# Low parts of the weights by TensorE and ACT, high parts by GpSimd, and new orders of the queues

## The chip, the cores and the metric
The kernel runs on one core of one Trainium2 chip. The metric is the device time of one execution in microseconds (us). It was run three times: median 262.05, lowest 261.84, highest 262.38.

## The reference
A block with adaptive layer norms around a diagonal state-space layer (64 complex states) and a feed-forward layer. x has 16 sequences of 256 steps and 256 channels, t is a vector of 256 for each sequence. All is fp32.

```python
mod = t @ Wm + bm
shift_a, scale_a, gate_a, shift_ff, scale_ff, gate_ff = jnp.split(mod, 6, axis=-1)
y_mod = _ln(y) * (1 + scale_a[:, None]) + shift_a[:, None]
a_y = _s5(y_mod, ...)
y = y + gate_a[:, None] * a_y
scale_c, shift_c = jnp.split(t @ Wc + bc, 2, axis=-1)
y_norm = _ln(y) * (1 + scale_c[:, None]) + shift_c[:, None]
y_mod = y_norm * (1 + scale_ff[:, None]) + shift_ff[:, None]
h = jax.nn.gelu(y_mod @ W1 + b1)
return y + gate_ff[:, None] * (h @ W2 + b2)
```

`_s5` scans x_k = Lam_bar x_{k-1} + B_bar u_k over the 256 steps; its output is 2 Re(C x) + D u. Lam_bar = exp(Lam dt) and B_bar = (Lam_bar - 1) / Lam * B. W1 is 256 x 1024, W2 is 1024 x 256.

## The kernel before
**Tiling.** The 16 sequences make 8 groups g of 2 (i = 0, 1). Channels lie on the 128 partitions, time on the columns, so a group is 512 columns. In groups after the first the state layer works on whole groups of 512 columns; in group 0 each sequence is a unit u of its own (256 columns), so unit 2 is group 1.

**Split products.** A product of fp32 accuracy is made of three matmuls (`split_product`, L1055 to L1058) on data in the faster format fp32r: each operand is a high part (the value rounded to fp32r) and a low part (what is left). So the weights B, C, W1 and W2 and the activations u, state, v and h all need a high part (a copy with a cast) and a low part (value less high part). W1 and W2 are handled in four chunks of 128x512 each. W2 is loaded into the buffer `h`, which the gelu writes later.

**Stages of a group.** `stats_of_x`, `rstd_of_x`, `normalise_x` (first norm), `turn_x` (transposes on TensorE), `high_u`, `low_u`, `sum_drive`, `swap_drive`, `rotate_cos` and `rotate_sin`, `make_drive`, `scan`, `swap_scanned`, `back_cos`, `back_sin`, `make_state`, `high_state`, `low_state`, `sum_states`, `add_skip`, `make_y1`, `turn_y1`, `stats_of_y1`, `rstd_of_y1`, second norm, `turn_yn`, `make_v`, `high_v`, `low_v`; then for f = 0 to 7 `f1` (W1), `gelu`, `low_h`, `f2` (W2), and `make_out`.

**Engines.** Each engine runs a list written out by hand, in order; engines meet through semaphores only. Group 0 and most of group 1's first half form a prologue, then loops over k overlap the state layer of group k with the feed-forward layer of group k-2 or k-3.
- SP issues loads and stores (L273 to L320).
- GpSimd (POOL, L322 to L444): the `pow` of the norms (`rstd_of_x` L325, `rstd_of_y1` L350), `normalise_x` from group 1 on (L340), `add_last_bias`, `make_modulation`, and the subtracts for `btl` (L412), `ctl` (L421), `w1l` (`low_w1`, L375) and `w2l` (`low_w2`, L379).
- VectorE (DVE, L446 to L866): statistics, the rotations, scan and states, the low parts of activations, and some thirty steps on single columns of `sc` and on tables of 256 columns that make dt, Lam_bar, the turns (L677 to L789). `step` and `after` order these by the semaphore `own_step`.
- ACT (L868 to L1051): copies out of PSUM, the high parts `w1h` (`high_w1`, L958) and `w2h` (`high_w2`, L962), the sine tables, and the gelu, which it computes twice, into `h` in fp32 (L879) and into `hh` in fp32r (L880, with `h_high`).
- TensorE (PE, L1053 to L1285). `keep_busy` (L1152) issues four products of zeros.

**Waits that the change touches.** A product of W1 writes one of two banks of `ps_h` and waits for the high part of the gelu two products back:

```python
def f1(g, f):
    i = NF * g + f
    ...
    if i >= 2:
        pe.wait_ge(h_high, i - 1)
```

`gelu(g, f)` waits for `low_h` and `f2` of four steps back, since `h` and `hh` have four slots. `rstd_of_x(u)` waits for the statistics of all sequences up to unit u (`stats_a_made`), `rstd_of_y1(u)` likewise.

Of the kernel before, what the change touches and what calls it, by code (L numbers as in the profile page):

```python
# [11 lines left out]
P = 128  # L12
# [19 lines left out]
def cond_seq_kernel(nc, pk_in, bt_in, cab_in, wall_in, xr_in, xt_in, w1_in, w2_in, out):  # L32
# [25 lines left out]
    with ExitStack() as ctx:  # L58
# [78 lines left out]
        hh, hl = sb("hh", [P, HS, GT], F32R), sb("hl", [P, HS, GT], F32R)  # L137

# [78 lines left out]
        f1_done = sem("f1_done")  # L217
        h_high = sem("h_high")
# [7 lines left out]
        VEC_CONSTS, POOL_CONSTS, MOD_STEPS = 9, 3, 6  # L226
# [96 lines left out]
        def _(pool):  # L323
# [64 lines left out]
            def make_modulation():  # L388
# [47 lines left out]
            rstd_of_y1(2)  # L436
            add_last_bias(0, 1)
            for k in range(3, NG + 2):
                add_last_bias(k - 2, 0)
                rstd_of_x(k + 1)  # L440
                normalise_x(k, 0)
                add_last_bias(k - 2, 1)
                normalise_x(k, 1)
                rstd_of_y1(k)  # L444

        @block.vector  # L446
        def _(dve):
# [228 lines left out]
            dve.wait_ge(pk_loaded, 16)  # L676
            step('rest', dve.tensor_scalar(c(1), vec(V_LS), E_REST, 1.0, ALU.mult, ALU.add))  # L677
            step('lr2', dve.tensor_tensor(c(15), lr, lr, ALU.mult))
            after('lr2')
            step('norm', dve.scalar_tensor_tensor(out=c(16), in0=li, scalar=li, in1=c(15), op0=ALU.mult, op1=ALU.add))  # L680
            after('norm')
            step('inv', dve.reciprocal(c(17), c(16)))
# [3 lines left out]
            after('inv')  # L686
            step('il_r', dve.tensor_tensor(c(18), lr, c(17), ALU.mult))
            after('dt')
            step('angle', dve.tensor_tensor(c(5), li, c(2), ALU.mult))
            stats_of_x(0, 0)  # L690
            after('angle')
            step('turn_up', dve.tensor_scalar(c(6), c(5), INV_TWO_PI, ROUND_TO_256TH, ALU.mult, ALU.add))
            after('il_r')
            step('il_rs', dve.tensor_tensor(c(20), c(18), sign[:, :], ALU.mult))
            after('inv')
            step('il_i', dve.tensor_tensor(c(19), li, c(17), ALU.mult))
            after('turn_up')
# [632 lines left out]
```

## Time and profile before

| | |
|---|---|
| median of three runs | 262.05 us |
| the profiled execution | 262.02 us |
| its span, first to last instruction | 260.2 us |
| mean granted clock of TensorE | 0.974 of 2.4 GHz |
| busy: TensorE / VectorE / ACT / GpSimd | 96% / 76% / 69% / 37% of the span |
| chain that ended last: TensorE / VectorE | 86% / 10% |

Busy shares are averages over a prologue and a long steady part with different limits; the rows below are therefore read by stretch. Times in rows count from the span's start. A row of the timeline has start, length, engine, line, operation, output and inputs, and how many instructions are merged; instructions of VectorE, ACT and TensorE overlap the next by a little, so what one costs in a row of many is the distance from start to start.

### The profile page before, as it was taken

The page shows a single profiled execution, that of the slowest core. Times are in us where ns is not written, and L with a number is a line of the kernel's source. Part 1 is how long each engine was busy: PE and PEld are TensorE (multiplying, and loading weights), DVE is VectorE, ACT ScalarE, POOL GpSimd, SP SyncE. Part 2 cuts the span into 40 slices and gives each one's busy share as a digit, 9 for nine tenths or more (in the row PEclk, how much of TensorE's full clock was granted, in tenths as well). Part 3 has the DMA queues.
Part 4 walks back from the last instruction along what each step waited for, and adds up shares of the span by engine and source line. Part 5 has one row for each costly group of instructions (what it writes and reads, how often), then busy time and mean ns, then how long its engine had stood idle before and what let it go on. Part 6 is the DMA issues. An engine that isn't in the chain of part 4 may idle for free.

```text
span 260.2 us, 3904 instructions
## 1 busy us (share of the span) xinstructions
PE 250.7 (96%) x1272; PEld 211.0 (81%) x1272; DVE 197.5 (76%) x472; ACT 178.7 (69%) x336; POOL 95.6 (37%) x138
## 2 busy tenths in 40 slices
PE   6898989999999999999999999999999999999994
PEld 5898866888888888888888888888888888887883
DVE  4999899899985989778986898598958784335222
ACT  2289287698758984888488857887589844866430
POOL 2368461977913190309230652147060006000000
PEclk9869599999999999999999999999999999999999
DMA  6999800060020002000100002000200020002002
GB/s 209 418 401 397 337 3 0 4 242 0 3 81 0 0 3 82 1 0 3 48 32 3 0 0 82 4 0 0 83 0 0 0 83 0 1 1 83 0 0 81
DMA packets 9332, 17.45 MB, mean 67 GB/s; under 512 B 864, under 2 KB 5088, under 8 KB 9184
## 3 DMA queue, kind: packets, MB, share of 16 engines
q1 hardware_dynamic: 8880, 16.78, 17.5%
q10 hardware_dynamic: 432, 0.43, 0.5%
q8 instruction: 10, 0.16, 0.3%
q14 instruction: 10, 0.08, 0.1%
HBM read 13.01 MB, written 4.19 MB: 66 GB/s over the span
## 4 chain that ended last, share of the span: by engine, by line
PE 86%; DVE 10%; DMA 1%; issue 1%; ACT 1%; POOL 0%; DVEq 0%; POOLq 0%
PE ps_h L1056 12%; PE ps_h L1058 11%; PE ps_ff L1056 11%; PE ps_h L1057 11%; PE ps_ff L1058 11%; PE ps_ff L1057 11%; PE ps_p L1056 3%; PE ps_p L1099 3%; PE ps_p L1058 3%; PE ps_p L1057 3%; PE ps_q L1148 2%; PE ps_q L1138 2%; DMA pk<-in_pk 1%; DVE stats_a L462 1%; DVE z L530 1%
## 5 line engine op out<-in xcount | busy, mean ns | idle before, releaser
L879 ACT ACTIVATE h<-ps_h,pk 128x512 f32<-128x512 f32 x64 | 44.4, 694 | 53.6 <-PE ps_h L1058 44.2
L609 DVE TENSOR_TENSOR hl<-h,hh 128x512 fp32r<-128x512 f32 x64 | 43.7, 689 | 28.1 <-ACT hh L880 27.3
L1056 PE MATMUL ps_h<-vh,w1l 128*128 128x512 f32 x128 | 51.9, 405 | 0.7 <-DVE vl L603 0.6
L1056 PE MATMUL ps_ff<-hh,w2l 128*128 128x512 f32 x128 | 51.2, 400 | 0.0
L1058 PE MATMUL ps_h<-vh,w1h 128*128 128x512 f32 x128 | 50.4, 394 | 0.0
L1058 PE MATMUL ps_ff<-hh,w2h 128*128 128x512 f32 x128 | 50.3, 393 | 0.0
L1057 PE MATMUL ps_h<-vl,w1h 128*128 128x512 f32 x128 | 50.2, 392 | 0.0
L1057 PE MATMUL ps_ff<-hl,w2h 128*128 128x512 f32 x128 | 49.9, 390 | 0.0
L880 ACT ACTIVATE hh<-ps_h,pk 128x512 fp32r<-128x512 f32 x64 | 44.1, 689 | 0.0
L1056 PEld LDWEIGHTS ps_h<-vh,w1l 128*128 128x128 f32 x128 | 24.1, 188 | 6.2 <-DVE vl L603 1.1
L1058 PEld LDWEIGHTS ps_ff<-hh,w2h 128*128 128x128 f32 x128 | 24.1, 188 | 5.6
L1058 PEld LDWEIGHTS ps_h<-vh,w1h 128*128 128x128 f32 x128 | 24.1, 188 | 5.6
L1057 PEld LDWEIGHTS ps_ff<-hl,w2h 128*128 128x128 f32 x128 | 24.1, 188 | 5.0
L1056 PEld LDWEIGHTS ps_ff<-hh,w2l 128*128 128x128 f32 x128 | 24.1, 188 | 4.6
L1057 PEld LDWEIGHTS ps_h<-vl,w1h 128*128 128x128 f32 x128 | 24.1, 188 | 4.3
L346 POOL TENSOR_SCALAR xn<-xs,neg_a,rstd_a 128x256 f32<-128x256 f32 x28 | 24.9, 896 | 0.8
L357 POOL TENSOR_TENSOR var_b<-mv_b,ln_eps 128x4 f32<-128x4 f32 x7 | 2.1, 299 | 62.1 <-DVE mv_b L584 62.1
L372 POOL TENSOR_SCALAR y<-y,gate_b 128x256 f32<-128x256 f32 x32 | 23.4, 744 | 0.0
L892 ACT ACTIVATE uh<-ps_p,mod 128x256 fp32r<-128x256 f32 x32 | 13.4, 475 | 11.1 <-PE ps_p L1099 6.5
L334 POOL TENSOR_TENSOR var_a<-mv_a,ln_eps 128x4 f32<-128x4 f32 x7 | 3.5, 499 | 46.3 <-DVE mv_a L467 46.3
L1159 PE MATMUL ps_h<-hh 128*128 128x512 f32 x52 | 17.5, 482 | 2.0 <-DVE hh L674 2.0
L904 ACT ACTIVATE skip<-ps_p,skip_shift,skip_scale 128x256 f32<-128x256 f32 x32 | 16.6, 586 | 0.1
(153 smaller groups left out, 467.0 us busy)
## 6 DMA issues: line engine op xcount, KB each, us to landing
y<-in_xt SPq DMA_DIRECT2D x8, 512.0 KB, 12.2
xs<-in_xr SPq DMA_DIRECT2D x7, 512.0 KB, 12.7
out_y<-y SPq DMA_DIRECT2D x14, 256.0 KB, 2.5
wall<-in_wall SPq DMA_DIRECT2D x1, 1280.0 KB, 10.4
w<-in_w SPq DMA_DIRECT2D x2, 512.0 KB, 9.1
h<-in_w SPq DMA_DIRECT2D x2, 512.0 KB, 12.6
wall<-in_wall SPq DMA_DIRECT2D x3, 256.0 KB, 5.7
xs<-in_xr SPq DMA_DIRECT2D x2, 256.0 KB, 3.9
```

The source lines that it names most:

```text
L346: pool.tensor_scalar(xn[:, t, :], x_rows(s, j), neg_a[:, t:t + 1], rstd_a[:, t:t + 1], ALU.add, ALU.mult).then_inc(xn_made, 1)
L372: last = pool.tensor_scalar(y_cols(s, d), y_cols(s, d), of(gate_b2, d, s), 1.0, ALU.add, ALU.mult)
L609: dve.tensor_tensor(hl[:, f % HS, :], h[:, f % HS, :], hh[:, f % HS, :].bitcast(F32), ALU.subtract)\
L879: act.activation(h[:, f % HS, :], ps_h[:, f % 2, :], ACT.Gelu_apprx_tanh, bias=vec(V_B1 + f))
L880: act.activation(hh[:, f % HS, :], ps_h[:, f % 2, :], ACT.Gelu_apprx_tanh, bias=vec(V_B1 + f))\
L892: last = act.activation(uh[:, d, slot(s)], bank(ps_p, s, d), ACT.Copy, scale=of(mod, SCALE_A + d, s))
L904: last = act.activation(skip[:, d, slot(s)], bank(ps_p, s, d), ACT.Identity, scale=of(skip_scale, d, s), bias=of(skip_shift, d, s))
L1056: pe.matmul(dst, wl, ah, start=start, stop=False)
L1057: pe.matmul(dst, wh, al, start=False, stop=False)
L1058: return pe.matmul(dst, wh, ah, start=False, stop=stop)
L1099: last = pe.transpose(bank(ps_p, s, d)[:, j * P:(j + 1) * P], xn[:, tile_of(i, j), d * P:(d + 1) * P], ident[:, :])
L1159: pe.matmul(ps_h[:, 1, :], hh[:, 0, 0:P], hh[:, 0, :], start=True, stop=True)
```

## The change
- TensorE makes the low parts of W1 and W2: `sum_low_w(n)` sums identity x w and minus identity x w_high in a bank of `ps_ff`, and ACT copies them out (`low_w`). `minus_ident` lies in `hh`.
- GpSimd casts the high parts of W1 and W2 (`high_w1`, `high_w2`), where ACT did, and in group 0 the high part of h (`high_h`), where ACT computed the gelu a second time.
- `btl` and `ctl` move from GpSimd to VectorE; ten steps on single columns move from VectorE to GpSimd.
- Four `keep_busy` of thirteen are left out.
- All engines' orders are new, in the prologue and in the loops.

```diff
+        minus_ident = hh[:, 1, 0:P]
...
+            def high_h(f):
+                pool.wait_ge(h_made, f + 1)
+                pool.tensor_copy(hh[:, f % HS, :], h[:, f % HS, :]).then_inc(h_high, 1)
+
+            def high_w1(c):
+                pool.wait_ge(w1_loaded[c // 2], 16)
+                pool.tensor_copy(w1h[:, c], w1[:, c]).then_inc(w1_high, 1)
+
+            def high_w2(c):
+                pair = slice(2 * c, 2 * c + 2)
+                pool.wait_ge(w2_loaded[c // 2], 16)
+                pool.tensor_copy(w2h[:, pair], w2[:, pair]).then_inc(w2_high, 1)
...
+            rstd_of_x(0)
+            rstd_of_x(1)
...
+            high_w1(0)
+            high_w1(1)
...
             rstd_of_x(2)
             normalise_x(1, 0)
+            high_w1(2)
+            high_w1(3)
+            high_w2(0)
+            high_w2(1)
             normalise_x(1, 1)
-            pool.wait_ge(c_high, 1)
-            pool.tensor_tensor(ctl[:, :], ct[:, :], cth[:, :].bitcast(F32), ALU.subtract).then_inc(c_low, 1)
-            low_w1(1)
-            low_w2(0)
+            high_w2(2)
+            rstd_of_y1(0)
             make_modulation()
-            low_w2(1)
-            rstd_of_y1(0)
-            low_w2(2)
             rstd_of_y1(1)
-            low_w2(3)
+            high_w2(3)
+            high_h(0)
             rstd_of_x(3)
             normalise_x(2, 0)
+            high_h(1)
             normalise_x(2, 1)
-            low_w1(2)
-            low_w1(3)
+            high_h(2)
+            high_h(3)
+            rstd_of_y1(2)
+            high_h(4)
+            high_h(5)
+            high_h(6)
+            high_h(7)
             add_last_bias(0, 0)
...
             make_drive(2)
+            scan(2)
             low_v(0, 0)
-            scan(2)
             low_v(0, 1)
             back_cos(2)
-            stats_of_x(2, 1)
             back_sin(2)
             make_state(2)
             high_state(2)
+            stats_of_x(2, 1)
             low_state(2)
-            low_h(0, 0)
             add_skip(1, 0)
             make_y1(1, 0)
             add_skip(1, 1)
-            low_h(0, 1)
+            low_h(0, 0)
             make_y1(1, 1)
...
@@ gelu
-                act.activation(h[:, f % HS, :], ps_h[:, f % 2, :], ACT.Gelu_apprx_tanh, bias=vec(V_B1 + f))
+                if i == NF:
+                    act.wait_ge(h_high, NF)
+                gelu_h = act.activation(h[:, f % HS, :], ps_h[:, f % 2, :], ACT.Gelu_apprx_tanh, bias=vec(V_B1 + f))
+                if g == 0:
+                    gelu_h.then_inc(h_made, 1)
+                    return
...
+            def low_w(n):
+                act.wait_ge(w_summed, n + 1)
+                if n < N_CHUNK:
+                    act.activation(w1l[:, n].rearrange("p k c -> p (k c)"), ps_ff[:, n % 2, :], ACT.Copy).then_inc(w1_low, 1)
...
+            def sum_low_w(n):
+                if n < N_CHUNK:
+                    pe.wait_ge(w1_high, n + 1)
+                    w, wh = w1[:, n], w1h[:, n]
...
+                if n == 0:
+                    pe.wait_ge(bd_made, 1)
+                elif n == 1:
+                    pe.wait_ge(gate_made, 1)
+                elif n <= N_CHUNK + 1:
+                    pe.wait_ge(w1_low, n - 1)
+                else:
+                    pe.wait_ge(w2_low, n - 1 - N_CHUNK)
+                pe.matmul(ps_ff[:, n % 2, :], ident[:, :], w.rearrange("p k c -> p (k c)"), start=True, stop=False)
+                pe.matmul(ps_ff[:, n % 2, :], minus_ident[:, :], wh.rearrange("p k c -> p (k c)"), start=False, stop=True)\
+                  .then_inc(w_summed, 1)
```

TensorE's new order, with `m` for `modulate`, up to the loop:

```
keep_busy 0, 1, 2; m_scale; m_shift; m_gate; turn_x(0,0); m_drive; turn_x(0,1); sum_low_w(0);
sum_drive(0,0); sum_drive(0,1); keep_busy(3); m_rest(0); keep_busy 4, 5; m_rest(1);
sum_low_w 1, 2, 3; sum_states(0,0); m_rest(2); sum_states(0,1); turn_y1(0,0); turn_x(1,0);
m_rest(3); turn_x(1,1); m_rest(4); turn_y1(0,1); sum_low_w(4); sum_drive(1,0); keep_busy(6);
sum_drive(1,1); sum_low_w(5); turn_yn(0,0); keep_busy(7); turn_yn(0,1); sum_low_w(6);
keep_busy(8); sum_low_w(7); f1(0,0); f1(0,1); f1(0,2); sum_states(1,0); f1(0,3);
sum_states(1,1); turn_x(2,0); f1(0,4); turn_x(2,1); turn_y1(1,0); f2(0,0); turn_y1(1,1);
f1(0,5); sum_drive(2,0); sum_drive(2,1); f2(0,1); f1(0,6); f2(0,2)
```

Its loop for k = 3 to 10 begins with f2(k-3,3), f1(k-3,7), turn_yn(k-2,0), f2(k-3,4), turn_yn(k-2,1) and f2(k-3,5) to (k-3,7), and goes on with the states, turns, drives and products of the next group, f1(k-2,0) to f1(k-2,6), interleaved with f2(k-2,0) to (k-2,2).

## Rows read from the trace of the kernel before
**Rows 1.** Busy time by stretch: us, PE, PEld, DVE, ACT, POOL busy, clock, DMA

```profile
42.83:72.36 29.53, 29.45 (x157) 24.95 (x158) 27.36 (x60) 22.62 (x43) 24.16 (x28) 1.00 0.16 55
72.36:99.98 27.62, 27.62 (x146) 23.26 (x145) 22.54 (x50) 21.12 (x40) 10.29 (x15) 1.00 0.06 20
```

**Rows 2.** The chain that ended last: start, us, what

```profile
42.19 0.59 DVE vl L603
42.83 0.50 PE ps_h L1056
```

**Rows 3.** Timeline of TensorE, start of f1(0,2)

```profile
45.94 0.47 PE L1056 MATMUL ps_h<-vh,w1l 128*128 128x512 f32 x1
```

**Rows 4.** Busy time by stretch of the prologue, as rows 1

```profile
11.35:18.20 6.85, 6.61 (x26) 6.13 (x27) 6.78 (x30) 5.06 (x13) 3.06 (x5) 0.51 1.01 412
...
25.00:31.80 6.80, 5.57 (x25) 5.25 (x25) 5.85 (x12) 1.97 (x4) 4.24 (x8) 0.50 0.98 377
...
sum 35.53, PE 31.76 PEld 28.08 DVE 33.95 ACT 23.90 POOL 19.02; mean PE 6.35 PEld 5.62 DVE 6.79 ACT 4.78 POOL 3.80
```

**Rows 5.** Timeline of VectorE around the first states

```profile
22.68 0.83 DVE L556 CAST state_h<-state 128x256 fp32r<-128x256 f32 x1
23.43 1.49 DVE L541 TENSOR_TENSOR back_s<-z_sw,sin_t 128x256 f32<-128x256 f32 x1
24.84 1.51 DVE L561 TENSOR_TENSOR state_l<-state,state_h 128x256 fp32r<-128x256 f32 x1
...
26.73 0.29 DVE L556 CAST state_h<-state 128x256 fp32r<-128x256 f32 x1
...
27.54 0.42 DVE L561 TENSOR_TENSOR state_l<-state,state_h 128x256 fp32r<-128x256 f32 x1
```

**Rows 6.** Timeline of GpSimd in the same stretch

```profile
23.32 1.32 POOL L377 TENSOR_TENSOR w1l<-w,w1h 128x512 fp32r<-128x512 f32 x1
24.60 1.47 POOL L382 TENSOR_TENSOR w2l<-h,w2h 128x512 fp32r<-128x512 f32 x1
```

**Rows 7.** Timeline of VectorE, steps on single columns

```profile
6.66 0.15 DVE L703 SCALAR_TENSOR_TENSOR sc<-sc 128x1 f32<-128x1 f32 x1
6.73 0.15 DVE L706 TENSOR_TENSOR sc<-pk,sc 128x1 f32<-128x1 f32 x1
...
7.00 0.69 DVE L710 SCALAR_TENSOR_TENSOR sc<-sc 128x1 f32<-128x1 f32 x1
...
13.77 0.54 DVE L743 TENSOR_TENSOR sc<-sc 128x1 f32<-128x1 f32 x1
```

**Rows 8.** Line 346 alone: durations in ns, least, median, most

```profile
L346 POOL TENSOR_SCALAR xn<-xs,neg_a,rstd_a x28: 541/710/2019, 17.9 to 179.9; 128x256 f32<-128x256 f32 x28
```

**Rows 9.** Timeline of GpSimd in group 3

```profile
68.20 1.51 POOL L372 TENSOR_SCALAR y<-y,gate_b 128x256 f32<-128x256 f32 x2
```

**Rows 10.** Timeline of VectorE, two casts of the state

```profile
45.73 0.43 DVE L556 CAST state_h<-state 128x512 fp32r<-128x512 f32 x1
...
68.78 0.59 DVE L556 CAST state_h<-state 128x512 fp32r<-128x512 f32 x1
```

**Rows 11.** The chain that ended last, at the full clock

```profile
72.60 0.23 PE ps_h L1057
...
75.60 0.87 PE ps_q L1138 x8
```

**Rows 12.** Timeline of TensorE, the modulation's fp32 products

```profile
18.79 1.85 PE L1164 MATMUL ps_h<-pk,wall 128*128 128x16 f32 x16
```

**Rows 13.** DMA issued from 3.04 us: KB, us from issue to landing

```profile
w<-in_w SPq DMA_DIRECT2D x1, 512.0 KB, 6.5
```

**Rows 14.** Timeline of ACT, the first gelu

```profile
44.53 0.69 ACT L879 ACTIVATE h<-ps_h,pk 128x512 f32<-128x512 f32 x1 [1.03 <-PE ps_h L1058]
```

**Rows 15.** Timeline of GpSimd, norm of group 2

```profile
44.40 0.55 POOL L334 TENSOR_TENSOR var_a<-mv_a,ln_eps 128x4 f32<-128x4 f32 x1 [6.76 <-DVE mv_a L467]
...
46.70 4.21 POOL L346 TENSOR_SCALAR xn<-xs,neg_a,rstd_a 128x256 f32<-128x256 f32 x4
```

More of the change, by code:

```diff
@@ L434, in _ @@
-            low_w1(3)
-            add_last_bias(0, 0)
-            rstd_of_y1(2)
-            add_last_bias(0, 1)
-            for k in range(3, NG + 2):
+            high_h(2)
[5 more added lines that the diff above has]
+            high_h(7)
+            add_last_bias(0, 0)
+            for k in range(3, NG + 3):
+                rstd_of_x(k + 1)
+                add_last_bias(k - 3, 1)
+                normalise_x(k, 0)
+                normalise_x(k, 1)
@@ L676, in _ @@
             dve.wait_ge(pk_loaded, 16)
+            step('lr2', dve.tensor_tensor(c(15), lr, lr, ALU.mult))
             step('rest', dve.tensor_scalar(c(1), vec(V_LS), E_REST, 1.0, ALU.mult, ALU.add))
[L678 to L682, printed above, removed]
             dve.wait_ge(dt_raised, 1)
@@ L701, in _ @@
             step('tf', dve.tensor_scalar(turn_f[:, :], steps[:, :], c(7), None, ALU.mult))
-            after('turn')
-            step('rest_a', dve.scalar_tensor_tensor(out=c(8), in0=c(7), scalar=-TWO_PI_A, in1=c(5), op0=ALU.mult,
-                op1=ALU.add))
-            after('dt')
-            dve.tensor_tensor(c(3), lr, c(2), ALU.mult).then_inc(re_dt_made, 1)
-            after('tf')
-            step('tw', dve.tensor_scalar(turn_w[:, :], turn_f[:, :], ROUND_TO_1, -ROUND_TO_1, ALU.add, ALU.add))
+            stats_of_x(0, 1)
+            normalise_first_x(0)
             after('rest_a')
@@ L711, in _ @@
                 op1=ALU.add))
-            normalise_first_x(0)
-            stats_of_x(0, 1)
+            dve.wait_ge(re_dt_made, 1)
+            step('mag_rest', dve.tensor_scalar(c(13), c(3), E_REST, 1.0, ALU.mult, ALU.add))
             after('rest_b')
@@ L789, in _ @@
                 op1=ALU.add).then_inc(ct_made, 1)
+            scan(1)
+            back_cos(0)
+            back_sin(0)
+            back_cos(1)
             make_state(0)
-            back_cos(1)
+            back_sin(1)
             high_state(0)
-            back_sin(1)
+            dve.wait_ge(c_high, 1)
+            dve.tensor_tensor(ctl[:, :], ct[:, :], cth[:, :].bitcast(F32), ALU.subtract).then_inc(c_low, 1)
             low_state(0)
             make_state(1)
+            add_skip(0, 0)
             high_state(1)
-            add_skip(0, 0)
             low_state(1)
-            make_rest()
             make_y1(0, 0)
@@ L846, in _ @@
                 low_h(k - 3, 5)
-                low_h(k - 3, 6)
-                low_h(k - 3, 7)
+                stats_of_x(k, 1)
                 back_cos(k)
                 back_sin(k)
+                low_h(k - 3, 6)
                 make_state(k)
                 high_state(k)
+                low_h(k - 3, 7)
                 low_state(k)
@@ L1018, in _ @@
             gelu(0, 2)
-            high_w1(3)
             high_u(2, 0)
@@ L1048, in _ @@
                 swap_drive(k, 0)
+                normalise_y1(k - 1, 0)
                 swap_drive(k, 1)
+                normalise_y1(k - 1, 1)
                 gelu(k - 2, 5)
-                normalise_y1(k - 1, 0)
+                gelu(k - 2, 6)
         @block.tensor
```

361 lines of the change are left out of this document (189 added, 172 removed).

## The prediction
> **What bounds the kernel now.** I read the stretches first. From 42.83 us, when the first feed-forward product starts, TensorE is busy without a break: 29.45 of 29.53 us in the first group, 27.62 of 27.62 in the next [rows 1], and the five stretches after it look the same. The chain that ended last crosses from VectorE to TensorE exactly there: the second `vl` at 42.19, then the first product at 42.83 [rows 2]. So the time has two parts: a prologue of 42.83 us, and a fixed amount of matmul work behind it. The change moves both ends of that joint, and nothing behind the first group, where a product waits for nothing in either order: I followed the new steady order with 1.40 us per product and found no input later than its turn.
>
> The first group lost a little already: 29.53 us, less the period of 27.62, less one pair of `sum_states` that this stretch holds more (12 matmuls at about 0.12, 1.43 us), leaves 0.5 us. A part is seen as f1(0,2), which starts at 45.94 where two products of 1.40 from 42.83 end at 45.6 [rows 3].
>
> In the prologue VectorE bounds: busy 33.95 of 35.53 us from 7.3 to 42.83 [rows 4]. The granted clock of TensorE is 0.51 (1.2 GHz) from 11.35 to 18.2 and 0.50 from 25 to 31.8, and full otherwise [rows 4].
>
> **What the change takes off VectorE.** Between 22.7 and 26.3 three VectorE instructions take 0.83, 1.49 and 1.51 us, where the same shapes take 0.29 and 0.42 a little later [rows 5]. Each ends 0.2 to 0.3 us behind the end of a two-input GpSimd subtract, the first behind `ctl`'s, the others behind those of `w1l` and `w2l` that take 1.32 and 1.47 us [rows 6]. That is 0.54 + 1.07 + 1.09 = 2.7 us. Earlier, 0.69 and 0.54 us of two one-column steps, against 0.15, lie under GpSimd's `btl` and `w1l` in the same way: 0.9 us [rows 7]. The change removes these subtracts (TensorE and ACT make the low parts), which can give all 3.6 us. Ten one-column steps go to GpSimd; they start about 0.07 us apart [rows 7], so 0.75 us. `btl` and `ctl` come to VectorE at 0.34 each start to start, 0.7 us back. On paper VectorE's load before the entry falls by 3.65 us.
>
> **What it puts in place.** (1) Eight casts of 128x512 on GpSimd. No row has one. Lower bound 0.54 us, the quickest one-input operation at half the width [rows 8], upper 1.32, the subtract of the same width [rows 6]; I take 1.08, twice that quickest one, the nearest kind. They read SBUF while VectorE works. One-input operations of GpSimd hold VectorE far less than subtracts: beside two that ran from 68.20, the 128x512 cast of the state took 0.59, against 0.43 at 45.73, beside a `pow` of four columns [rows 9, 10]. I charge 0.13 for each one of the ten that lie in the VectorE run before the entry: 1.3 us; bounds 0 and about 4, four casts each holding one instruction for its whole length.
>
> (2) Eight pairs of matmuls, identity x w and minus identity x w_high. The second is of the form that runs in 0.23 [rows 11]. The first is fp32 and 512 wide; the nearest row is the fp32 transposes, eight in 0.87, so 0.11 for 128 columns and 0.44 for 512 [rows 11]. Lower bound 0.23; upper, by the 16-column fp32 matmuls (sixteen in 1.85 us) scaled by columns, over 3 us [rows 12]. I take 0.44 + 0.23 = 0.67, in all 5.4 us, against four `keep_busy` less (16 x 0.23 to 0.3, 3.7 to 4.8 us). The Trainium skill, "FP8 and Floating Point Precision", TensorE Precision Notes, has true fp32 take four passes; by that a pair costs 4 x 0.23 + 0.23 = 1.15 us, an estimate, and the three pairs ahead of `sum_states(0,0)` cost 1.4 us more where TensorE is the last to be ready.
>
> (3) ACT exchanges eight copies of 0.6 us for eight of 0.6 to 0.7 out of PSUM, and makes group 0's gelu once, not twice: eight times 0.59 less. It had slack; 0 on the path. DMA issues do not change; w1's first half lands 6.5 us after its issue at 3.0, about when GpSimd asks for it [rows 13]. The new minus identity and the ten small steps on GpSimd (0.2 to 0.6 each) lie ahead of the pk landing or beside work; k_r2 and k_i2 are ready before `c_tmp` is asked for.
>
> **The new prologue, walked by these durations.** `turns_made` moves from 11.96 to about 13.5, since the tables' steps now stand behind `normalise_first_x` and the modulation; cos and sin are still there by 14.8. sum_low_w(0) stands ahead of sum_drive(0,0) on TensorE: 11.65 to 12.3, or 13 at the half clock; sum_drive(0,0) ends near 14.9, as before. rotate_cos(0,0) starts at 16.35 (16.18 before), low_state(0) ends at 23.05 (26.35 before), sum_states(0,0) has to wait for sum_low_w(3), that is for GpSimd's fourth cast, and starts at 24.5 to 25 (26.50 before). rotate_cos(1,0) comes at 32.8 (35.53 before), and low_v(0,1) ends at about 39.6 to 40.1. With 1.3 us for the held instructions less what falls into waits, f1(0,0) starts near **40.9**: 1.9 us earlier.
>
> **What it takes back in the first group.** f1(g,f) waits for h_high >= 8g + f - 1 (line 1068). In group 0 GpSimd now signals that, and its queue reads high_h(0), rstd_of_x(3), normalise_x(2,0), high_h(1), normalise_x(2,1), high_h(2), high_h(3), rstd_of_y1(2), high_h(4). With T the start of f1(0,0):
> - gelu(0,0) runs from T+1.7 [rows 14], one pass to T+2.4, the cast to T+3.5. f1(0,2) could run at T+2.8: stall 0.7.
> - rstd_of_x(3) needs stats_of_x(2,1), which now stands behind high_state(2) on VectorE and ends at T+3.4 (back_cos, back_sin, state, cast, statistics). It took 44.40 to 46.70, and two normalisations half of 4.21 us [rows 15]; for a VectorE less crowded than then I take 2.2 + 1.6. Then high_h(1) is done at T+8.3. TensorE has done f1(0,2) and sum_states(1,0) by T+5.6: f1(0,3) waits about 2.6 (bounds 1.8 to 3.8).
> - high_h(2) behind normalise_x(2,1): 0 to 1, I take 0.2. high_h(4) behind rstd_of_y1(2), itself behind turn_y1(1,1): 0 to 0.6, I take 0.3.
> Sum 3.8 us, bounds 2.5 and 5.5. Behind gelu, VectorE's low_h and GpSimd are in time for the rest.
>
> **Sum.** The profiled execution took 262.02 us, span 260.2; the median is 262.05, the same. 262.02 - 1.9 + 3.8 - 0.5 (the old loss of the first group, which the new one contains) = **263.4 us**. A tenth is rounding; a change under 0.2% (0.52 us) could not be told from none.
>
> **Rivals.**
> *VectorE's relief wins.* The casts take 0.7 us and hold nobody, TensorE's pairs are covered, so f1(0,0) starts at 39.6, 3.2 earlier; stalls at their lower bound, 2.5. 262.02 - 3.2 + 2.5 - 0.5 = 260.8. It decides from the point at which the entry comes 3.3 us earlier. For it: VectorE's load falls by 3.65. Against it: the walk has VectorE waiting some 2 us for TensorE and ACT. Chance 0.26.
> *The casts hold VectorE as the subtracts did.* From 19 to 27 GpSimd has four casts and two normalisations beside unbroken VectorE work; if three hold one instruction each for 0.65 us more than I charge, the entry is 42.8 and the time 262.02 + 3.8 - 0.5 = 265.3. The cast at 68.78 speaks against it [rows 10], the three held instructions show what a hold looks like [rows 5]. The Trainium skill, "SBUF — State Buffer", Who interferes with whom, has a two-input VectorE instruction and any GpSimd instruction that reads SBUF exclude each other for a whole instruction, whichever comes first; that is this case, and the trace agrees for subtracts (0.42 to 1.51 us) and only partly for one-input operations (0.43 to 0.59). Chance 0.16.
> *The two terms cancel* (entry 2.6 to 3.2 earlier, stalls 3.3): 262.0. Chance 0.12.
> *The forecast*, own range 262.6 to 264.8: 0.46.
> That the edit does nothing is a case only if its parts cancel, as above.
>
> **How the numbers follow.** Faster by over 0.2%: nearly the first rival, 0.26. Within 0.2%: the cancelling case and the forecast's lower edge, 0.17. Slower: the rest, 0.57. The range 260.6 to 265.8 takes in the first rival's value and the hold's; about one in ten lies out on each side (TensorE cold for longer, or the stall's upper bound with the late entry).
>
> **What would show it.** Right: no VectorE instruction of 128x256 over 0.6 us between 19 and 27; f1(0,0) at 40 to 42; a gap of 2 to 4 us on TensorE ahead of f1(0,3), released by a GpSimd cast of `hh`; from the second group on 27.6 us per group. Wrong: no gap there (then the cast comes earlier than its place in the queue lets me think), an entry outside 39 to 43, a steady period other than 27.6, or the clock low in other stretches.

## The result: 266.5 us, 1.6% slower, and the profile after

The median of four runs after the change is 266.5 us (266.35 to 266.74), against 262.2 us for four runs of the kernel before (261.84 to 262.92): ratio 1.0161, with a 95% interval of 1.0137 to 1.0185. A few executions of most kernels below are some per cent longer at a lower granted clock: the ratios leave them out, the medians take them in. The sign is the one forecast, the size is not: 263.4 was forecast, with 265.8 as the upper end. The profiled execution took 266.35 us, its span is 264.3, where 262.02 and 260.2 stood before.

The busy time by stretch shows where TensorE's granted clock was low (the columns are those of [rows 1]):

```profile
9.60:16.20 6.60, 6.24 (x23) 4.74 (x23) 6.53 (x25) 3.50 (x9) 1.61 (x5) 0.51 1.03 423
16.20:50.30 34.10, 29.64 (x164) 22.52 (x163) 31.10 (x74) 23.82 (x46) 20.94 (x35) 1.00 0.47 179
50.30:53.70 3.40, 3.40 (x10) 2.85 (x11) 0.00 (x0) 0.00 (x0) 1.57 (x3) 0.51 0.37 88
53.70:264.00 210.30, 206.37 (x1052) 172.82 (x1051) 151.23 (x327) 145.87 (x271) 67.94 (x100) 1.00 0.08 27
```

Before, the clock was half from 11.35 to 18.2 and again from 25 to 31.8 [rows 4]. Now the second of these stretches is at the full clock, and a new one at half (1.2 GHz) lies inside the first group, from 50.3 to 53.7, where VectorE and ACT do nothing at all.

TensorE's waits in the first group are all of one kind (the engine and line that waited, and for what; us in total, times, longest):

```profile
PE ps_h L1103 <- POOL hh L393: 3.8, 3, 3.1
```

They stand on its timeline as follows. The rows are f1(0,0), f1(0,2), the last product of `sum_states(1,0)`, f1(0,3) with its first four products, the first of `sum_states(1,1)`, and f1(0,6):

```profile
41.71 0.50 PE L1103 MATMUL ps_h<-vh,w1l 128*128 128x512 f32 x1
...
44.90 0.47 PE L1103 MATMUL ps_h<-vh,w1l 128*128 128x512 f32 x1 [0.17 <-POOL hh L393]
45.21 0.40 PE L1104 MATMUL ps_h<-vl,w1h 128*128 128x512 f32 x1
45.44 0.39 PE L1105 MATMUL ps_h<-vh,w1h 128*128 128x512 f32 x1
...
46.95 0.27 PE L1105 MATMUL ps_p<-state_h,cth 128*128 128x256 f32 x1
50.30 0.80 PE L1103 MATMUL ps_h<-vh,w1l 128*128 128x512 f32 x1 [3.08 <-POOL hh L393]
50.89 0.63 PE L1104 MATMUL ps_h<-vl,w1h 128*128 128x512 f32 x1
51.32 0.63 PE L1105 MATMUL ps_h<-vh,w1h 128*128 128x512 f32 x1
51.74 0.63 PE L1103 MATMUL ps_h<-vh,w1l 128*128 128x512 f32 x1
...
53.02 0.42 PE L1103 MATMUL ps_p<-state_h,ctl 128*128 128x256 f32 x1
...
63.49 0.47 PE L1103 MATMUL ps_h<-vh,w1l 128*128 128x512 f32 x1 [0.60 <-POOL hh L393]
```

Two things are to be seen. The entry, f1(0,0), comes at 41.71, 1.1 us earlier than before [rows 2]. And f1(0,3) costs twice: TensorE stands for 3.08 us, and then its products come 0.43 us apart, where they come 0.23 apart in f1(0,2). From 50.30 to 53.02 are 2.72 us for six products that otherwise take 1.40; with the half-speed start of `sum_states(1,1)` the low clock costs 1.6 us.

GpSimd's timeline says why the second cast was late:

```profile
44.14 0.61 POOL L393 CAST hh<-h 128x512 fp32r<-128x512 f32 x1 [8.55 <-ACT h L921]
45.14 0.55 POOL L350 TENSOR_TENSOR var_a<-mv_a,ln_eps 128x4 f32<-128x4 f32 x1 [0.39 <-DVE mv_a L528]
45.66 0.67 POOL L351 TENSOR_SCALAR neg_a<-mv_a 128x4 f32<-128x4 f32 x1
46.42 1.04 POOL L353 TENSOR_TENSOR rstd_a<-var_a,minus_half 128x4 f32<-128x4 f32 x1
47.56 2.12 POOL L362 TENSOR_SCALAR xn<-xs,neg_a,rstd_a 128x256 f32<-128x256 f32 x2
49.64 0.60 POOL L393 CAST hh<-h 128x512 fp32r<-128x512 f32 x1
```

The cast of the second h takes 0.6 us, but it stands in the queue behind the norm of group 2: a wait for VectorE's statistics until 45.14, three small operations to 47.46, and a normalisation of 2.12 us.

On VectorE, these are the last statistics before that norm, the late `rotate_cos(0,0)`, and the steps beside GpSimd's casts of the weights:

```profile
17.36 0.48 DVE L568 SCALAR_TENSOR_TENSOR rot_c<-ps_q,bd,cos_t 128x256 f32<-128x256 f32 x1 [0.34 <-ACT bu_sw L962]
...
22.34 0.82 DVE L596 TENSOR_TENSOR back_c<-z,cos_t 128x256 f32<-128x256 f32 x1
23.09 0.82 DVE L609 TENSOR_TENSOR state<-back_c,back_s 128x256 f32<-128x256 f32 x1
23.84 0.83 DVE L602 TENSOR_TENSOR back_s<-z_sw,sin_t 128x256 f32<-128x256 f32 x1
24.59 0.70 DVE L617 CAST state_h<-state 128x256 fp32r<-128x256 f32 x1
25.21 0.41 DVE L836 TENSOR_TENSOR ctl<-ct,cth 128x256 fp32r<-128x256 f32 x1
...
44.81 0.25 DVE L528 BATCH_NORM_AGGREGATE mv_a<-stats_a 128x2 f32<-128x6 f32 x2
```

GpSimd's casts of the same stretch:

```profile
22.10 1.54 POOL L397 CAST w1h<-w 128x512 fp32r<-128x512 f32 x2
23.59 1.55 POOL L402 CAST w2h<-h 128x512 fp32r<-128x512 f32 x2
```

Four casts of about 0.77 us, and four VectorE steps in a row that take 0.82, 0.82, 0.83 and 0.70 instead of 0.41 and 0.28; behind the last cast, at 25.21, a step takes 0.41 again.

### The profile page after: what moved, and what is told of

It is laid out like the page before. It is cut to its first block, busy times and chain, and to the rows that moved or that the text cites. A ratio compares the mean times of both kernels' runs of the same rounds, so it can differ in the third digit from the quotient of the medians.

```text
span 264.3 us, 3935 instructions
## 1 busy us (share of the span) xinstructions
PE 253.2 (96%) x1280; PEld 209.6 (79%) x1280; DVE 194.7 (74%) x464; ACT 176.2 (67%) x329; POOL 96.5 (37%) x155
## 4 chain that ended last, share of the span: by engine, by line
PE 80%; DVE 10%; POOL 4%; issue 2%; ACT 2%; DMA 1%; DVEq 0%; POOLq 0%
PE ps_h L1103 11%; PE ps_ff L1103 11%; PE ps_ff L1105 11%; PE ps_ff L1104 11%; PE ps_h L1105 10%; PE ps_h L1104 10%; PE ps_q L1195 2%; PE ps_p L1103 2%; PE ps_p L1105 2%; PE ps_p L1104 2%; PE ps_q L1185 2%; PE ps_p L1146 2%; DMA pk<-in_pk 1%; PE ps_ff L1225 1%; PE ps_h L1206 1%
## 5 line engine op out<-in xcount | busy, mean ns | idle before, releaser
L1103 PE MATMUL ps_h<-vh,w1l 128*128 128x512 f32 x128 | 52.6, 411 | 3.8 <-POOL hh L393 3.8
L925 ACT ACTIVATE hh<-ps_h,pk 128x512 fp32r<-128x512 f32 x56 | 38.9, 695 | 0.0
L547 DVE SCALAR_TENSOR_TENSOR ul<-ps_p,mod,uh 128x256 fp32r<-128x256 f32 x32 | 13.8, 473 | 10.8 <-ACT uh L937 10.8
L362 POOL TENSOR_SCALAR xn<-xs,neg_a,rstd_a 128x256 f32<-128x256 f32 x28 | 21.1, 761 | 0.2
L674 DVE SCALAR_TENSOR_TENSOR y<-ps_ff,mod,y 128x256 f32<-128x256 f32 x32 | 13.4, 478 | 9.1 <-PE ps_ff L1105 8.4
L631 DVE SCALAR_TENSOR_TENSOR y<-ps_p,mod,y 128x256 f32<-128x256 f32 x32 | 13.9, 478 | 6.2 <-PE ps_p L1105 6.0
```

Of the source, the lines that this page charges most:

```text
L362: pool.tensor_scalar(xn[:, t, :], x_rows(s, j), neg_a[:, t:t + 1], rstd_a[:, t:t + 1], ALU.add, ALU.mult).then_inc(xn_made, 1)
L547: dve.scalar_tensor_tensor(out=ul[:, d, slot(s)], in0=bank(ps_p, s, d), scalar=of(mod, SCALE_A + d, s), in1=uh[:, d, slot(s)].bitcast(F32) ...
L631: last = dve.scalar_tensor_tensor(out=y_cols(s, d), in0=bank(ps_p, s, d), scalar=of(mod, GATE_A + d, s), in1=y_cols(s, d), op0=ALU.mult, o ...
L674: return dve.scalar_tensor_tensor(out=y_cols(s, d), in0=ps_ff[:, d, slot(s)], scalar=of(mod, GATE_F + d, s), in1=y_cols(s, d), op0=ALU.mul ...
L925: act.activation(hh[:, f % HS, :], ps_h[:, f % 2, :], ACT.Gelu_apprx_tanh, bias=vec(V_B1 + f))\
L1103: pe.matmul(dst, wl, ah, start=start, stop=False)
```

## The experiments

Each kernel was timed in five rounds on one chip together with the kernel before. The ratio stands against that one, whose median was 261.89 to 262.06 us. It was 262.2 when the change itself was timed, so what an experiment gains on the 266.5 us of the change is good to about 0.3 us. Fifteen kernels ran. A trace shows one execution; where that one lies far from the median, the text says so.

### Is it the wait for GpSimd's cast?

**e1** takes GpSimd's cast of h out: ACT computes the gelu twice in group 0 too, as before the change. All else of the change stays.

```diff
-                if i == NF:
-                    act.wait_ge(h_high, NF)
...
-                if g == 0:
-                    gelu_h.then_inc(h_made, 1)
-                    return
...
-            high_h(0)
...
-            high_h(7)
```

> The changed kernel, but ACT computes group 0's gelu twice, as before the change, and GpSimd casts no h; all else as changed. Theory A (GpSimd's queue holds back h_high): the 3.2 us gap ahead of f1(0,3), the 1.7 us that the half clock cost behind it and the 0.8 us ahead of f1(0,6) go, 0.3 us of wait for the second gelu pass come back: 266.5 - 5.4 = 261.1 us, and f1(0,0) still starts at 41.7. Rival B (the loss sits in the new orders of the loops or in the identity matmuls): 264 us or more, though the gap is gone.

Measured: 261.66 us, ratio 0.9990 (0.9977 to 1.0004). 4.8 us less than with the change, and TensorE's one wait in the first group is a short one for `xn`:

```profile
41.89 0.50 PE L1090 MATMUL ps_h<-vh,w1l 128*128 128x512 f32 x1
...
49.91 0.66 PE L1133 MATMUL ps_p<-ident,xn 128*128 128x128 f32 x4 [0.50 <-POOL xn L362]
```

So the whole loss hangs on this one part. What is left of the change can't be told from no change at all.

**e2** leaves the casts on GpSimd and changes only what f1 waits for. In group 0 ACT reads the bank of `ps_h` once, so `h_made` already says that the bank is free; `h_high` says it only after the cast.

```diff
-                    pe.wait_ge(h_high, i - 1)
+                    pe.wait_ge(h_made if g == 0 else h_high, i - 1)
```

> The changed kernel, but in group 0 f1 waits for ACT's gelu (h_made), which alone reads its bank, and no longer for GpSimd's cast. GpSimd keeps all eight casts and their places. Theory A: the gaps ahead of f1(0,3) and f1(0,6) go without any work taken off GpSimd; turn_x(2,0) may wait 0.3 to 0.5 us for its normalisation; 266.5 - 5.3 = 261.2 us. Rival C (GpSimd is simply too full in this stretch, and the casts are needed by low_h and f2 anyway): the gap moves to f2(0,0) or f2(0,1), 264 us or more.

Measured: 262.11 us, ratio 1.0003 (0.9988 to 1.0019), 0.9 us more than expected, and no more than the kernel before. In its trace (of the slowest execution, 262.92 us) TensorE waits once in the first group, for `xn`:

```profile
50.90 0.66 PE L1146 MATMUL ps_p<-ident,xn 128*128 128x128 f32 x4 [0.76 <-POOL xn L362]
```

The casts as such cost nothing that shows against the kernel before; the wait for them does. f1 needed the bank, not `hh`.

**e8** goes the other way: the kernel before, with TensorE's old order, and only the cast of group 0 moved to GpSimd at the change's places in the queue.

```diff
             low_w2(3)
+            high_h(0)
             rstd_of_x(3)
             normalise_x(2, 0)
+            high_h(1)
             normalise_x(2, 1)
+            high_h(2)
...
```

> The kernel before with one part of the change: in group 0 GpSimd casts h, at the places of its queue that the change gives it (high_h(0) ahead of rstd_of_x(3), high_h(1) between the two normalisations). TensorE's order stays the old one, in which f2(0,0), both states and turn_x(2,0) stand ahead of f1(0,3). Walked: high_h(1) ends at 50.9, TensorE comes to f1(0,3) at 50.6, so a wait of 0.3; f1(0,4) waits some tenths: 262.5 to 263.5 us, and the clock stays up. If the cast alone makes the loss, whatever TensorE's order: 266 us.

Measured: 262.66 us, ratio 1.0020 (1.0007 to 1.0033). The one wait for a cast is short, and it stands ahead of f1(0,2), not of f1(0,3) as was expected:

```profile
47.63 0.47 PE L1074 MATMUL ps_h<-vh,w1l 128*128 128x512 f32 x1 [0.43 <-POOL hh L378]
```

f1(0,3) waits for nothing. In the old order f2(0,0), both `sum_states` and turn_x(2,0) stand between f1(0,2) and f1(0,3), which starts 8.1 us behind f1(0,0) (52.27 and 44.15); the cast that it needs ends at 7.1. In the new TensorE order f1(0,3) stands one `sum_states` behind f1(0,2) and is due at 5.4. So the cast alone does not make the loss; it needs the new TensorE order too. In e8 VectorE's statistics also stand at their old, earlier place; what that is worth is shown by e13. (The trace is of the slowest of e8's executions, 264.1 us, which entered late, at 44.15.)

### What does the clock cost?

**e4** puts 13 products without use into the gap, so that TensorE is busy until f1(0,3) may start.

```diff
             sum_states(1, 0)
+            pe.wait_ge(w2_low, 4)
+            for _ in range(13):
+                pe.matmul(ps_ff[:, 1, :], w1h[:, 0, 0, 0:P], vh[:, 0, :], start=True, stop=True)
             f1(0, 3)
```

> The changed kernel with 13 matmuls more on TensorE, of data that is there, into a bank of ps_ff that is free, in the gap between sum_states(1,0) and f1(0,3). Nothing else waits for them. They take 13 x 0.23 = 3.0 us and fit in the 3.2 us gap. If the slow f1(0,3) (2.7 us against 1.4) is the clock's fall through that gap, the granted clock stays at 1.0, and the time is 266.5 - 1.7 = 264.8 us. If the clock falls for another reason, or f1(0,3) is slow for want of something else, 266.5 us or a little more.

Measured: 264.84 us, ratio 1.0112 (1.0098 to 1.0126). f1(0,3) starts at 50.27, where it started at 50.30, but the granted clock stays full:

```profile
47.00:53.70 6.70, 6.63 (x35) 5.34 (x35) 2.96 (x6) 0.83 (x3) 4.74 (x7) 1.00 0.17 53
```

266.5 less 264.8 is 1.7 us: the price of the low clock behind the gap, shown apart from the gap itself. From trace to trace it is 1.5 us, counted from f1(0,3) to turn_x(2,0) (50.30 to 54.02 in the change, 50.27 to 52.46 in e4); the two ratios to the kernel before differ by 0.0049, or 1.3 us.

**e3** moves the second cast ahead of the norm.

```diff
             high_h(0)
+            high_h(1)
             rstd_of_x(3)
             normalise_x(2, 0)
-            high_h(1)
```

> The changed kernel with one swap in GpSimd's queue: high_h(1) ahead of rstd_of_x(3) and normalise_x(2,0), not behind. If only that one cast stood in a bad place, the gap ahead of f1(0,3) goes and the time is 261 to 262. My reading: it moves. rstd_of_x(3) starts 1.0 us later, at 46.1, so high_h(2) ends at 52.2, while TensorE would want f1(0,4) at 49.6: a gap of 2.6 there in place of 3.2, still long enough for the clock to fall: 265 to 266.5 us.

Measured: 265.98 us, ratio 1.0145 (1.0120 to 1.0170). The gap is not gone but split: in place of the one of 2.6 us that was expected ahead of f1(0,4) there are two, ahead of turn_x(2,0) and of f1(0,4). GpSimd is late by the same work, and the next in its queue are asked for too:

```profile
50.50 0.65 PE L1146 MATMUL ps_p<-ident,xn 128*128 128x128 f32 x4 [1.05 <-POOL xn L362]
...
52.22 0.47 PE L1103 MATMUL ps_h<-vh,w1l 128*128 128x512 f32 x1 [1.07 <-POOL hh L393]
```

The clock fell here as well; by stretch:

```profile
50.00:54.00 4.00, 2.43 (x10) 1.85 (x11) 1.31 (x4) 1.42 (x3) 2.69 (x5) 0.85 0.32 110
54.00:60.00 6.00, 6.00 (x31) 5.22 (x30) 3.52 (x12) 3.35 (x7) 0.65 (x2) 0.81 0.51 189
```

One of its six executions took 263.94 us at a mean granted clock of 0.987; the others took 265.75 or more at 0.981. It seems that the clock did not fall in that one, which is 2 us below the median.

**e13** is the change itself, with VectorE's statistics for that norm earlier by three steps.

```diff
             back_cos(2)
+            stats_of_x(2, 1)
             back_sin(2)
             make_state(2)
             high_state(2)
-            stats_of_x(2, 1)
```

> The change itself, with stats_of_x(2,1) directly behind back_cos(2) on VectorE, ahead of back_sin, state and its cast: about 1.2 us earlier. Theory: the gap ahead of f1(0,3) is the chain statistics, rstd_of_x(3), normalise_x(2,0), high_h(1) on GpSimd, so it shrinks from 3.2 to about 2.0 us. If the granted clock still falls behind a gap of 2 us: 266.5 - 1.2 = 265.3 us. If it doesn't, 1.7 less: 263.6 us. Rival (the gap hangs on the gelu and the casts alone, not on the statistics): 266.5 us.

Measured: 263.62 us, ratio 1.0047 (1.0026 to 1.0068), the lower of the two values expected.

```profile
48.47 0.51 PE L1103 MATMUL ps_h<-vh,w1l 128*128 128x512 f32 x1 [1.28 <-POOL hh L393]
48.81 0.40 PE L1104 MATMUL ps_h<-vl,w1h 128*128 128x512 f32 x1
49.05 0.39 PE L1105 MATMUL ps_h<-vh,w1h 128*128 128x512 f32 x1
```

The wait is 1.28 us instead of 3.08, and behind it the products are 0.23 apart: no low clock. The span falls by 3.2 us, 1.8 of it the wait, 1.6 the clock, less 0.3 more at f1(0,2). One edit on VectorE, an engine that none of TensorE's waits in the first group names, thus gives back most of the loss: it heads the chain statistics, norm, cast, product.

### Where does the earlier entry come from?

**e6** replaces the first product of each identity pair by a cheap one on the high part. It leaves the weights' low parts at zero. `plus_ident` is the identity in fp32r, made by one more operation of GpSimd. Base is e1.

```diff
-                pe.matmul(ps_ff[:, n % 2, :], ident[:, :], w.rearrange("p k c -> p (k c)"), start=True, stop=False)
+                pe.matmul(ps_ff[:, n % 2, :], plus_ident[:, :], wh.rearrange("p k c -> p (k c)"), start=True, stop=False)
```

> e1 with the fp32 half of every identity pair replaced by a one-pass fp32r product of the high part, so that each pair takes 0.46 us and not 1.15 (2.3 at the half clock for the first). It leaves the weights' low parts at zero. If the pairs are hidden but for the first: sum_drive(0,0), which stands behind sum_low_w(0), starts 0.8 us earlier, the entry moves by 0.3 to 0.5: 261.2 us. Rival P (TensorE's queue sets the entry): 8 x 0.7 = 5.5 us less on it show as 1.5 us or more: 260.1 us or less.

Measured: 266.11 us, ratio 1.0137 (1.0101 to 1.0174): less work for TensorE, and 4.4 us slower than e1, where both values expected were below e1's. By stretch:

```profile
25.00:27.50 2.50, 2.38 (x9) 1.65 (x9) 2.50 (x5) 2.05 (x5) 2.50 (x4) 0.57 1.04 399
27.50:30.00 2.50, 2.50 (x14) 2.50 (x14) 2.11 (x5) 0.00 (x0) 1.60 (x3) 0.50 0.72 268
```

TensorE had waited 1.31 us for a cast of w1 before 24.44, and its clock then fell; f1(0,0) came at 44.17, behind VectorE's `vl` and 2.3 us later than in e1. This trace is of the fastest of six executions, 263.6 us, so it shows about half of the loss. The other five had a lower mean granted clock still (0.955 to 0.967, against 0.972); no trace shows where.

**e10** adds three 512-column products ahead of each cheap pair (low parts at zero as in e6), so that TensorE is again as busy as with the real pairs.

```diff
+                for _ in range(3):
+                    pe.matmul(ps_ff[:, n % 2, :], plus_ident[:, :], wh.rearrange("p k c -> p (k c)"), start=True, stop=True)
```

> e6 with three products of 512 columns more ahead of each cheap identity pair, so that TensorE streams as many columns as with the fp32 pairs (1.15 us a pair). Low parts of the weights are zero, as in e6. In e6 the granted clock fell to 0.5 between 26 and 33 us, in e1 it did not. Theory K (the fp32 pairs, by their length, keep the clock up while the states are made): the clock stays at 1.0 from 20 us on and the time goes back to e1's 261.7 (261.2 to 262.2), from 266.1. If e6 is slow for what it computes or for its longer GpSimd queue: 266.

Measured: 261.80 us, ratio 0.9984 (0.9968 to 0.9999).

```profile
25.00:27.50 2.50, 1.93 (x10) 1.30 (x9) 2.50 (x6) 2.49 (x5) 2.50 (x4) 1.00 1.03 397
27.50:30.00 2.50, 2.37 (x21) 2.30 (x21) 2.46 (x7) 0.23 (x1) 1.99 (x2) 1.00 0.65 250
```

Filler alone brings 4.3 us in the median. The two traces show 1.0 us of it at the entry (43.16 for 44.17), as e6's is its fastest execution and e10's, 262.52 us, one of its slower ones. The long identity pairs are thus not a burden of the change but what keeps its clock up between 25 and 32 us.

**e14** asks the same of the kernel before: two more `keep_busy` where its clock fell.

```diff
             modulate_rest(3)
+            keep_busy(13)
             modulate_rest(4)
+            keep_busy(14)
             sum_states(0, 0)
```

> The kernel before with two more keep_busy (eight products of zeros) between and behind modulate_rest(3) and (4). Theory L: before loses by its half clock from 25 to 31.8 us, which the change's identity pairs remove, and that is a part of the change's earlier entry: with the stretch at full clock the entry comes about 1 us earlier, 261.0 us. Rival: VectorE alone sets the entry in the kernel before, so that the clock there costs nothing: 262.0 us, and the change's 1.1 us come from VectorE's lighter load alone.

Measured: 261.29 us, ratio 0.9969 (0.9951 to 0.9987). The entry, and the stretch whose clock was 0.50 in [rows 4]:

```profile
25.00:31.80 6.80, 4.98 (x34) 3.93 (x33) 6.55 (x15) 2.64 (x6) 4.08 (x8) 1.00 0.98 374
```
```profile
41.78 0.51 PE L1056 MATMUL ps_h<-vh,w1l 128*128 128x512 f32 x1 [0.63 <-DVE vl L603]
```

With VectorE's load untouched, f1(0,0) comes 1.05 us earlier than before (0.2 of that is an earlier start of this execution), as early as the change brings it. In the median e14 gains 0.7 us.

**e5** (base e1) moves the four casts of weights between 22.1 and 25.1 behind `normalise_x(1, 1)`, away from VectorE's first states, and the pairs that need them, with ACT's copies of them, to later places; keep_busy(6) is left out. The part on GpSimd:

```diff
+            normalise_x(1, 1)
             high_w1(2)
             high_w1(3)
             high_w2(0)
             high_w2(1)
-            normalise_x(1, 1)
```

> e1 (the changed kernel with group 0's gelu computed twice by ACT, no cast of h on GpSimd), and four weight casts of GpSimd behind normalise_x(1,1) instead of between the two normalisations; sum_low_w(2) and (3) and their copies move behind the first states, keep_busy(6) is left out. Theory H (a cast holds VectorE's two-input steps by up to its own 0.6 us): the four VectorE instructions from 22.3 to 25.2 that take 0.70 to 0.83 us fall to 0.3 to 0.5, the first state_l ends 0.8 to 1.6 us earlier and f1(0,0) starts at 40.3 to 41.3 in place of 41.9: 260.3 to 261.3 us. Rival P (TensorE's queue sets the entry): VectorE is earlier at 25 us, but f1(0,0) stays at 41.7 to 42: 261.5 us.

Measured: 265.81 us, ratio 1.0127 (1.0099 to 1.0155), 4.5 us above the upper end of what was expected. The four VectorE steps fell to 0.28 to 0.61 us, but others were held in their place (0.83, 1.09, 0.69, 0.71), and TensorE stood:

```profile
24.73 0.36 PE L1090 MATMUL ps_p<-state_h,ctl 128*128 128x256 f32 x1 [2.17 <-DVE state_l L614]
...
27.85 0.55 PE L1090 MATMUL ps_p<-state_h,ctl 128*128 128x256 f32 x1 [1.39 <-DVE state_l L614]
```

Between 27.5 and 33 its clock was 0.50. **e7** is e5 with the first pair between the two drives:

```diff
-            sum_low_w(0)
             sum_drive(0, 0)
+            sum_low_w(0)
             sum_drive(0, 1)
```

> e5 and sum_low_w(0) behind sum_drive(0,0), nothing left out of the computation. If both moves add up: f1(0,0) 0.3 to 0.5 us earlier than in e5, 260.0 to 261.0 us, faster than both kernels. If the first rotation waits for something else: as e5.

Measured: 268.04 us, ratio 1.0233 (1.0202 to 1.0264), a gap of 3.0 us before 27.9 and the low clock behind it: missed for the same reason. **e9** is e5 with three `keep_busy` in these gaps.

```diff
             sum_low_w(1)
+            keep_busy(9)
+            keep_busy(10)
             sum_states(0, 0)
             modulate_rest(2)
+            keep_busy(11)
```

> e5 with three keep_busy more (two behind sum_low_w(1), one behind modulate_rest(2)), in the stretches of 2.2 and 1.4 us in which TensorE stood idle. Theory K: the clock, which fell at 27.3 in e5, stays up, and of e5's 265.8 us only the later pairs remain: 262 to 263 us. It also shows whether GpSimd's casts cost VectorE less when they come later: by e5's rows no, they hold other steps as long (the second state_l ended at 27.7 in e5 and at 28.0 in e1), so no gain on e1's 261.7. Rival: e5 is slow since the pairs stand in front of the drives of group 1, whatever the clock: 265 us.

Measured: 263.05 us, ratio 1.0034 (1.0014 to 1.0053). The clock stays full behind these gaps, which gives 2.8 us back, but with the late casts and pairs the kernel is still 1.4 us slower than e1. What the holds cost at the entry could not be taken apart in this way: the casts find VectorE busy wherever they stand.

### The first pair, and the best version

**e11** is e1 with the first pair behind both drives, **e12** is e1 with the statistics early (the edit of e13), **e15** has both.

```diff
-            sum_low_w(0)
             sum_drive(0, 0)
             sum_drive(0, 1)
+            sum_low_w(0)
```

> e1 with sum_low_w(0) behind both drives of group 0. At the half clock that pair takes 2.3 us ahead of the first drive. If it is on the path: sum_drive(0,0) starts 0.7 us earlier, rotate_cos(0,0) at 17.0 in place of 17.4, f1(0,0) 0.3 to 0.4 earlier: 261.3 us. If the order moves TensorE's busy stretches enough for the clock to fall near 26 us, as in e5 and e7: 264 us or more.

> e1 with stats_of_x(2,1) directly behind back_cos(2) on VectorE, where it was before the change. GpSimd has no cast of h here, so rstd_of_x(3) can start with the statistics, some 1.8 us earlier, and the wait of 0.5 us ahead of turn_x(2,0) goes: 261.2 us. If that wait is only moved (state_low is 0.9 us later and sum_states(1,0) waits for it): 261.7 us, as e1.

> e12 (gelu on ACT twice in group 0, statistics of x(2,1) early) and the first identity pair behind both drives (e11). If the two add: 261.2 - 0.15 = 261.0 us. If the late pair only moves the wait, as the entry of e11 suggests: 261.2 us.

Measured: e11 261.51 us, ratio 0.9976 (0.9957 to 0.9995); e12 261.21, ratio 0.9954 (0.9936 to 0.9972); e15 260.72, ratio 0.9945 (0.9925 to 0.9966). In e11 the drive found itself waiting for VectorE instead:

```profile
14.71 0.58 PE L1090 MATMUL ps_q<-uh,btl 128*128 128x256 f32 x1 [1.67 <-DVE btl L797]
```

Counted from the second first-group normalisation (L531, at 10.30 there and 9.44 with the change), `rotate_cos(0,0)` is 0.46 us earlier, but f1(0,0) 0.5 later. This trace is of the slowest of e11's executions, 262.56 us, and its clock stayed at 0.50 until 20.5 us, so it says little about the pair. A better comparison is e15 with e12, which differ by this edit alone. First `rotate_cos(0,0)` and f1(0,0) of e12, then of e15:

```profile
17.37 0.48 DVE L560 SCALAR_TENSOR_TENSOR rot_c<-ps_q,bd,cos_t 128x256 f32<-128x256 f32 x1 [0.34 <-ACT bu_sw L949]
41.72 0.50 PE L1090 MATMUL ps_h<-vh,w1l 128*128 128x512 f32 x1
...
16.81 0.48 DVE L560 SCALAR_TENSOR_TENSOR rot_c<-ps_q,bd,cos_t 128x256 f32<-128x256 f32 x1
41.09 0.50 PE L1090 MATMUL ps_h<-vh,w1l 128*128 128x512 f32 x1
```

Both traces are of executions below the median (260.54 and 259.91 us). Counted from the same normalisation (at 9.48 and 9.35), e15 is 0.43 us earlier at the first and 0.50 at the second. So the pair at the half clock, ahead of the drives, cost about 0.5 us at the entry in these traces. The medians differ by as much (261.21 and 260.72), but the intervals of the ratios overlap, as do those of e1 and e11: the gain shows in one pair of traces and isn't proven by the times. e15 came out below both values expected for it (261.0 and 261.2).

In e12 TensorE has no wait between 42 and 52 us, the one for `xn` included. e12 and e15 are faster than both kernels, by 0.5% against before.

## Why the prediction was wrong, point by point

**What bounds, and the steady part: right.** From the second group on nothing changed: 213.3 us lay between f1(0,0) and the last product before (256.13 less 42.83), 213.6 in e1 with all the new orders.

**The stalls of the first group: right in sum.** Forecast 0.7 + 2.6 + 0.2 + 0.3 = 3.8 us; measured 0.17 + 3.08 + 0 + 0.60 = 3.85 us, from the release named, GpSimd's cast of `hh` behind rstd_of_x(3) and normalise_x(2,0). The single terms were off and cancelled, which is luck: 0.5 us too much at f1(0,2), 0.5 too little at f1(0,3), 0.2 too much at f1(0,4), 0.3 too little at f1(0,6). The cast itself was over-sized: 0.6 us, not 1.08; near the lower bound of 0.54, which came from the quickest one-input operation at half the width. The norm was longer than allowed instead: 4.5 us from 45.14 to the next cast at 49.64, where 2.2 + 1.6 was taken.

**The step that failed: what a stall does to the clock.** The sum charged the gap for its own length only. f1(0,3) was then run at 0.51 of the clock, which is 1.6 us in the profile and 1.7 between the change and e4. The prediction had this as "TensorE cold for longer" among what lies outside the range, without a price. [rows 4] held a warning, a clock of 0.50 over a stretch in which TensorE is idle for 1.2 of 6.8 us, but no clean case of a fall behind a gap. In the kernel before, the clock fell at 25.0, while TensorE was still busy with 16-column products of the modulation, and its wait came a little later, at the low clock already:

```profile
25.00:26.00 1.00, 0.28 (x2) 0.17 (x1) 1.00 (x1) 0.78 (x1) 1.00 (x1) 0.50 1.03 403
...
26.50 0.55 PE L1056 MATMUL ps_p<-state_h,ctl 128*128 128x256 f32 x1 [1.23 <-DVE state_l L561]
```

**The entry, 40.9 forecast, 41.71 measured.** The walk was late at each of its marks: rotate_cos(0,0) 17.36 for 16.35, sum_states(0,0) 26.09 for 24.5 to 25, rotate_cos(1,0) 34.21 for 32.8. Two terms in it were too small. A pair was taken at 0.67 us. At the full clock it takes 1.15 (40.56 to 41.71); the first one, at the half clock, 2.27 (12.42 to 14.69). The 0.44 in it came from transposes of 128 columns, and that price does not scale to this product, which takes 0.92. The Trainium skill, "FP8 and Floating Point Precision", TensorE Precision Notes, has true fp32 take four passes, and the prediction's estimate from it was 1.15: the trace agrees, and that price should have been in the sum. And the casts held VectorE: the four rows from 22.34 alone show 1.65 us, against 1.3 charged for everything. The reading of [rows 10], a cast of the state that took 0.59 for 0.43, was too mild a case to go by. The Trainium skill, "SBUF — State Buffer", Who interferes with whom, was the ground of a rival; the trace agrees that a cast of GpSimd holds a VectorE step as well (0.82 for 0.41 beside casts of 0.77). The rival's time of 265.3 is nearer to the result than the forecast, but not for its reason, since it put the entry at 42.8.

At `sum_states(0,0)` the walk had the wrong one last. It let TensorE wait for sum_low_w(3), with `low_state(0)` done at 23.05; in the trace VectorE finished that step at 25.95, and TensorE waited for it:

```profile
26.09 0.36 PE L1103 MATMUL ps_p<-state_h,ctl 128*128 128x256 f32 x1 [0.70 <-DVE state_l L622]
```

At the entry the first pair cost about 0.5 us (e15 against e12). What the holds cost there is not shown: e5 and e9 could not part them from the rest.

**Why the entry is earlier at all: the reason given is not borne out.** The forecast gave it to VectorE's lighter load. e14 gives the kernel before the same entry, 41.78, by filler products alone. e6 has the change's VectorE order and the low clock, and enters at 44.17, later than before. The walk had left the second cold stretch out of account. With the clock full in that stretch in both, e1 enters at 41.89 and e14 at 41.78 (or 41.96 without its earlier start): VectorE's lighter load, with all that the change puts in its place, shows no gain. What the lighter load would bring by itself stays open.

**The sum of the misses**, in the profiled execution: 263.4, + 0.8 entry, + 1.6 clock, + 0.3 that is left over by subtraction (the old loss of 0.5 was taken off in full, and part of it may have stayed), + 0.2 around the span (2.05 us, 1.82 before) = 266.3, against 266.35.

**The rivals.** VectorE's relief did not win (entry 39.6 was wanted). The parts did not cancel.

**The signs.** The entry between 40 and 42, the gap of 2 to 4 us and its release, a cast of `hh`, came as named. Two signs went against the forecast: steps of 128x256 over 0.6 us on VectorE between 19 and 27, four of them in a row from 22.34, and a low clock in another stretch.

## What to carry to other kernels

Ask of each wait what it protects: f1 needed a free bank, which ACT's gelu gave, and waited for a cast on another engine whose queue stood behind a norm (e2: 4.4 us for one word). When a chain crosses an in-order queue, price all that stands ahead in it and look for its first link; moving VectorE's statistics by three steps was worth 2.9 us (e13). And price a gap on TensorE with what follows it: the products behind it may run at half speed (1.5 to 1.7 us here, behind a gap of 3.1). Look at the granted clock by stretch before work is taken off TensorE; here filler was worth more than leaving work out.

## What had not been expected of the hardware

- Taking work off TensorE cost 4.4 us (e6 against e1), and filler without use gave 4.3 back (e10). e6 and e10 differ by the filler alone, and the granted clock between 25 and 30 us was 0.50 to 0.57 in one and 1.00 in the other.
- A wait of 3.1 us was followed by 3.4 us at 0.51 of the clock, and two waits of about 1.1 us with 0.7 us of work between them by a low clock too (e3). A single one of 1.3 us was not in e13, but one of 1.3 us in e6 was: the length of a wait alone does not tell.
- A cast of 128x512 on GpSimd takes 0.60 us in a quiet stretch, and 0.77 between 22 and 25 us beside VectorE's two-input steps, which it doubles from 0.41 to 0.82; later ones beside VectorE's work took up to 1.15.
